# Who rounds a projected side, who takes its remainder, and where these steps stand in an attention loop

## The edit

A side's first bfloat16 piece is made by ScalarE straight from the bank, with the bias added in the same operation. VectorE then takes bank plus bias minus that piece in one operation, from PSUM; before, VectorE wrote bank plus bias, ScalarE cast that, and GpSimd (in start-up VectorE) subtracted. The second cast (ScalarE) and the second remainder (GpSimd) stay. Rows are rounded by VectorE instead of ScalarE in the loop. The places of sides, values, row turns and one output step move, and TensorE's masks are those of the second head of four instead of the last.

```diff
-TURN_AT = [[13, 16], [11, 19], [11, 19]]
-SIDE_AT = [22, 27, 32, 37]
+TURN_AT = [[13, 17], [11, 20], [11, 20]]
+SIDE_AT = [23, 30, 38, 42]
-V_AT = [25, 30]
+V_AT = [27, 34]
-OUT_AT = [5, 13]
+OUT_AT = [5, 14]
-HIGH_AT, LOW_AT, SIDE_BIAS_AT, V_BIAS_AT = 1, 1, 1, 1
-CAST_AT, REST_AT, CAST2_AT, REST2_AT = 2, 4, 5, 8
+HIGH_AT, LOW_AT, V_BIAS_AT = 1, 2, 2
+CAST_AT, REST_AT, CAST2_AT, REST2_AT = 1, 3, 5, 12
-ON_PE = 3
+ON_PE = 1
...
-        def first_rest(eng, s, m):
-            full = qk_full[:, s % NFULL, :]
-            eng.wait_ge(cast1, s + 1)
-            eng.tensor_tensor(full, full, parts[:, 0, m, :], ALU.subtract).then_inc(rest1, 1)
...
         def second_rest(eng, s, m):
-            eng.wait_ge(rest1, s + 1)
+            eng.wait_ge(qk_out, s + 1)
             eng.wait_ge(cast2, s + 1)
...
# GpSimd
                             if c == (at + REST2_AT) // 4:
                                 second_rest(pool, (b + 1) * NT + n, SIDES[n])
-                            if c == (at + REST_AT) // 4:
-                                first_rest(pool, (b + 1) * NT + n, SIDES[n])
...
# ScalarE
-            def cast_first(s, m, b, first=False):
-                act.wait_ge(qk_out, s + 1)
+            def cast_first(s, m, b, bank, first=False):
+                act.wait_ge(qk_proj, s + 1)
...
-                act.activation(parts[:, 0, m, :], qk_full[:, s % NFULL, :], ACT.Copy).then_inc(cast1, 1)
+                act.activation(parts[:, 0, m, :], bank[:, :], ACT.Identity, bias=b_qk[:, m:m + 1]).then_inc(cast1, 1)
...
-                        for c in range(NC):
-                            if u == TURN_AT[b][c] + HIGH_AT:
-                                round_xT(b + 1, c, bank_m)
...
# VectorE
+            def round_xT(n, c, bank):
+                dve.wait_ge(x_turned, NC * n + c + 1)
+                dve.wait_ge(shifted_x, n)
+                dve.wait_ge(qk_proj, NT * n)
+                dve.wait_ge(v_proj, NV * n)
+                dve.tensor_copy(xT_high[:, c, :], bank[:, :]).then_inc(xT_rounded, 1)
...
-            def side_bias(s, m, bank):
-                dve.wait_ge(qk_proj, s + 1)
+            def first_rest(s, m, bank):
+                dve.wait_ge(cast1, s + 1)
...
-                dve.tensor_scalar(qk_full[:, s % NFULL, :], bank[:, :], b_qk[:, m:m + 1], None, ALU.add).then_inc(qk_out, 1)
+                dve.scalar_tensor_tensor(out=qk_rest[:, s % NFULL, :], in0=bank[:, :], scalar=b_qk[:, m:m + 1],
+                                         in1=parts[:, 0, m, :], op0=ALU.add, op1=ALU.subtract).then_inc(qk_out, 1)
```

More of the change, by code:

```diff
@@ L135, in rotate_then_attend_then_feed_forward @@
         bank_ctx_t = bank_c[:, HALF:2 * HALF]
-        qk_full = sb("qk_full", [P, NFULL, S])
+        qk_rest = sb("qk_rest", [P, NFULL, S])
         xT_low = sb("xT_low", [P, NC, S], F32R)
@@ L272, in rotate_then_attend_then_feed_forward @@
         cast1 = sem("cast1")
-        rest1 = sem("rest1")
         cast2 = sem("cast2")
@@ L350, in pool_masks @@
             blk, j, q = unit(u)
-            return b * POOL_MASKS + 3 * blk + j + 1 - 3 * FIRST_ON_PE
+            return b * POOL_MASKS + 3 * blk + j + 1 - (j > ON_PE) - 3 * FIRST_ON_PE
         def by_dve(u):
@@ L428, in store_parts @@
                               parts[:, part, m:m + 1, :].broadcast_to([P, n, S])).then_inc(stored[i], 16)
-        def first_rest(eng, s, m):
-            full = qk_full[:, s % NFULL, :]
-            eng.wait_ge(cast1, s + 1)
-            eng.tensor_tensor(full, full, parts[:, 0, m, :], ALU.subtract).then_inc(rest1, 1)
         def second_rest(eng, s, m):
-            eng.wait_ge(rest1, s + 1)
+            eng.wait_ge(qk_out, s + 1)
             eng.wait_ge(cast2, s + 1)
-            eng.tensor_tensor(parts[:, 2, m, :], qk_full[:, s % NFULL, :], parts[:, 1, m, :], ALU.subtract).then_inc(rest2, 1)
+            eng.tensor_tensor(parts[:, 2, m, :], qk_rest[:, s % NFULL, :], parts[:, 1, m, :], ALU.subtract).then_inc(rest2, 1)
         @block.sync
@@ L696, in _, with round_first @@
             masks(0, 0, NT)
[L698 to L705, removed]
+            def round_first(c, bank):
+                act.wait_ge(x_turned, c + 1)
+                act.wait_ge(row_done, 2)
+                act.wait_ge(normed, NT)
                 act.activation(xT_high[:, c, :], bank[:, :], ACT.Copy).then_inc(xT_rounded, 1)
-            def cast_first(s, m, b, first=False):
-                act.wait_ge(qk_out, s + 1)
+            def cast_first(s, m, b, bank, first=False):
+                act.wait_ge(qk_proj, s + 1)
                 if s == NT * b and not first:
@@ L713, in cast_first @@
                         act.wait_ge(stored[i], stored_before(b))
-                act.activation(parts[:, 0, m, :], qk_full[:, s % NFULL, :], ACT.Copy).then_inc(cast1, 1)
+                act.activation(parts[:, 0, m, :], bank[:, :], ACT.Identity, bias=b_qk[:, m:m + 1]).then_inc(cast1, 1)
             def cast_second(s, m):
-                act.wait_ge(rest1, s + 1)
-                act.activation(parts[:, 1, m, :], qk_full[:, s % NFULL, :], ACT.Copy).then_inc(cast2, 1)
+                act.wait_ge(qk_out, s + 1)
+                act.activation(parts[:, 1, m, :], qk_rest[:, s % NFULL, :], ACT.Copy).then_inc(cast2, 1)
             for c in range(NC):
-                round_xT(0, c, pair[c])
+                round_first(c, pair[c])
+            act.wait_ge(wscaled, 1)
+            cast_first(0, SIDES[0], 0, bank_e[0], first=True)
             for n, m in enumerate(SIDES):
-                cast_first(n, m, 0, first=True)
+                if n + 1 < NT:
+                    cast_first(n + 1, SIDES[n + 1], 0, bank_e[n + 1], first=True)
                 cast_second(n, m)
@@ L794, in batch @@
                             if u == at + CAST_AT:
-                                cast_first(s, SIDES[n], b + 1)
+                                cast_first(s, SIDES[n], b + 1, bank_m)
             for b in range(B):
@@ L1233, in _ @@
             dve.tensor_tensor(w_v_parts[:, 1, :, :], w_v[:, :, :], w_v_parts[:, 0, :, :], ALU.subtract).then_inc(w_split, 1)
-            side_bias(0, SIDES[0], bank_e[0])
+            first_rest(0, SIDES[0], bank_e[0])
             for n, m in enumerate(SIDES):
-                first_rest(dve, n, m)
                 if n + 1 < NT:
-                    side_bias(n + 1, SIDES[n + 1], bank_e[n + 1])
+                    first_rest(n + 1, SIDES[n + 1], bank_e[n + 1])
                 second_rest(dve, n, m)
@@ L1341, in batch @@
                         aggregate(0, TILES - NT)
+                    if not last and u - HIGH_AT in TURN_AT[b]:
+                        round_xT(b + 1, TURN_AT[b].index(u - HIGH_AT), bank_m)
                     if not last and u - LOW_AT in TURN_AT[b]:
                         split_xT(b + 1, TURN_AT[b].index(u - LOW_AT), bank_m)
-                    if not last and u - SIDE_BIAS_AT in SIDE_AT:
-                        n = SIDE_AT.index(u - SIDE_BIAS_AT)
-                        side_bias((b + 1) * NT + n, SIDES[n], bank_m)
+                    if not last and u - REST_AT in SIDE_AT:
+                        n = SIDE_AT.index(u - REST_AT)
+                        first_rest((b + 1) * NT + n, SIDES[n], bank_m)
                     if not last and u - V_BIAS_AT in V_AT:
```

## What the kernel has to compute

```python
x = rotate(x, theta, phi)
x = layernorm(x) * (1 + scale(t)) + shift(t)
q, k, v = x @ Wq + bq, x @ Wk + bk, x @ Wv + bv      # 16 heads of 16
p = softmax(where(mask, -inf, q @ k.T / 4 + bias))   # bias: 4 x 16 x 512 x 512, float32
x = x + (p @ v) @ Wo + bo
return x + gelu2(layernorm(x) * g2 + beta2) @ W1 ... @ W2
```

## Baseline

| what | before |
|---|---|
| time, median of 3 runs | 496.72 us (496.55 to 496.83) |
| profiled execution | 497.98 us |
| its span | 496.2 us |
| TensorE (matmul) busy | 437.1 us, 88% |
| ScalarE busy | 356.9 us, 72% |
| VectorE busy | 345.2 us, 70% |
| GpSimd busy | 293.9 us, 59% |
| mean granted clock of TensorE | 0.983 |

### Profiler output for the unedited kernel

The page is one execution under the profiler, slowest core; times in us unless marked ns, Lnnn a source line. Parts: engine busy times, 40 slices in busy tenths (PEclk is TensorE's granted clock), DMA queues, the critical chain, the costliest instruction groups (busy, mean ns, idle before and its releaser), DMA issues.

```text
span 496.2 us, 9812 instructions
## 1 busy us (share of the span) xinstructions
PE 437.1 (88%) x3262; PEld 316.0 (64%) x3262; DVE 345.2 (70%) x959; ACT 356.9 (72%) x614; POOL 293.9 (59%) x245
## 2 busy tenths in 40 slices
PE   2694979999979998898999989988999789999997
PEld 1361647665656675566667656666676677888885
DVE  5688765777857867867776788779898656364542
ACT  5377976789877768988767899877999663627170
POOL 0292472799998079999906999987585341010000
PEclk9995899999999999999999999999999999999999
DMA  7989985769996556999765699998870200000001
GB/s 245 354 289 242 313 253 158 232 208 333 370 283 205 197 158 220 358 344 314 233 238 154 214 327 327 311 302 277 261 278 2 96 0 22 21 23 21 22 21 44
DMA packets 71302, 102.56 MB, mean 207 GB/s; under 512 B 4566, under 2 KB 37846, under 8 KB 71254
## 3 DMA queue, kind: packets, MB, share of 16 engines
q1 hardware_dynamic: 71250, 101.96, 65.0%
q10 hardware_dynamic: 4, 0.00, 0.0%
HBM read 87.26 MB, written 14.68 MB: 205 GB/s over the span
## 4 chain that ended last, share of the span: by engine, by line
PE 45%; POOL 22%; ACT 10%; DVE 9%; issue 8%; DMA 3%; SPq 2%; DVEq 0%; ACTq 0%; POOLq 0%
POOL ring L550 12%; PE bank_t L957 10%; PE bank_c L968 7%; PE bank_t L1062 6%; PE bank_s L942 5%; ACT scores L733 4%; POOL scores L575 2%; PE bank_m L997 2%; PE bank_c L1078 2%; PE bank_m L1078 2%; DVE scores L1269 2%; DMA probs<-in_x 2%; PE bank_m L886 2%; PE bank_m L876 2%; PE bank_s L1062 2%
## 5 line engine op out<-in xcount | busy, mean ns | idle before, releaser
L733 ACT ACTIVATE scores<-scores,row_low 128x512 f32<-128x512 f32 x256 | 177.5, 720 | 49.6 <-DVE row_low L1269 47.6
L1269 DVE CUSTOM_DVE_ANT_0 scores<-bank_s,ring 128x512 f32<-128x512 f32 x256 | 169.3, 684 | 55.5 <-PE bank_s L947 25.8
L550 POOL TENSOR_TENSOR ring<-ring,mask_add 128x1024 f32<-128x1024 f32 x90 | 193.3, 2148 | 0.0
L957 PE MATMUL bank_t<-cst,scores 128*128 128x128 f32 x1024 | 155.7, 275 | 7.0 <-ACT scores L733 3.2
L957 PEld LDWEIGHTS bank_t<-cst,scores 128*128 128x128 f32 x1024 | 125.8, 142 | 44.8 <-issue 10.1
L942 PE MATMUL bank_s<-stack_k,stack_q 96*128 96x512 bf16 x256 | 100.1, 391 | 21.3 <-DVE row_low L1269 16.5
L742 ACT ACTIVATE probs<-bank_t 128x512 f32<-128x512 f32 x160 | 93.6, 585 | 6.6 <-PE bank_t L957 6.6
L1279 DVE COPY probs<-bank_t 128x512 f32<-128x512 f32 x96 | 65.8, 686 | 0.5 <-PE bank_t L957 0.5
L968 PE MATMUL bank_c<-probs,V 128*32 128x256 f32 x1024 | 63.1, 388 | 1.5 <-issue 1.5
L942 PEld LDWEIGHTS bank_s<-stack_k,stack_q 96*128 96x128 bf16 x256 | 25.1, 98 | 49.9 <-DVE row_low L1269 31.6
L968 PEld LDWEIGHTS bank_c<-probs,V 128*32 128x32 f32 x1024 | 30.6, 111 | 24.2 <-issue 8.0
(11 more groups left out here) (150 smaller groups left out, 590.9 us busy)
## 6 DMA issues: line engine op xcount, KB each, us to landing
ring<-in_fside_Bx16xSxS SPq DMA_DIRECT2D x128, 512.0 KB, 6.3
stack_q<-term_rows SPq DMA_DIRECT2D x16, 384.0 KB, 4.1
stack_k<-term_rows SPq DMA_DIRECT2D x16, 384.0 KB, 6.0
term_rows<-parts SPq DMA_DIRECT2D x14, 384.0 KB, 5.5
term_rows<-parts SPq DMA_DIRECT2D x14, 256.0 KB, 5.2
term_rows<-parts SPq DMA_DIRECT2D x18, 128.0 KB, 5.0
probs<-in_x SPq DMA_DIRECT2D x4, 512.0 KB, 10.4
w_raw<-in_L_cond_W SPq DMA_DIRECT2D x2, 1024.0 KB, 6.5
```

The costliest lines, as they stand in the source:

```text
L550: pool.tensor_tensor(src, src, mask_add[:, bass.ds(b * NT + q, 2), :], ALU.add).then_inc(masked, 1)
L733: act.activation(scores[:, u % NSC, :], scores[:, u % NSC, :], ACT.Exp, scale=-1.0, bias=row_low[:, u % NSC:u % NSC + 1]).then_inc(exped, 1)
L957: mm = pe.transpose(t_bank(b, u)[:, P * k:P * k + P], scores[:, u % NSC, P * k:P * k + P], ident)
L1269: dve.tensor_tensor_reduce(out=scores[:, u % NSC, :], in0=s_bank(b, u)[:, :], in1=ring[:, slot_of(b, c), u % 4 // 2, u % 2, :], scale=-1.0 ...
```

## Measured

The edit saved 5.1% of the run time.

The changed kernel took 471.82 us (median of 4 runs, 471.30 to 472.35); the kernel before took 496.77 us beside it. The ratio is 0.9492 (95% interval 0.9472 to 0.9513), 24.9 us less. The profiled execution has a span of 470.1 us.

What follows compares the result with a forecast made beforehand. The prediction took GpSimd's masks, late from an in-order queue, to set the pace in stretches of the attention batches, no engine being full throughout; 6.5 us from GpSimd plus 4 us from VectorE's waits gave 486 us, 8 in 10 for 476 to 495.

Steps and rivals of the forecast that it cites:

- GpSimd's term: Attention batches: GpSimd relieved of 12 subtractions, its stretches on the chain shrink by at most 8%; 6.5 us taken.
- the term of VectorE's waits: Attention batches: of VectorE's 26.6 us of waits, most overlap with a busy TensorE; 4 us taken as reaching the end.
- The 25 us windows: Two attention stretches before the change: GpSimd busy 24.75 and 25.00 of 25 us, ScalarE 22.87 and 23.17.
- 22 us against 39 in the others: GpSimd's stretches on the chain that ended last: some 39, 39 and 22 us in the three batches.
- took nothing for the start-up: Start-up loses four VectorE operations, but the chain there runs through a transfer and GpSimd; no gain counted.
- 12.3 us of its waits: VectorE's waits for ScalarE in the kernel before, to end with the six roundings of rows moved to VectorE.
- The way to slower: VectorE waits for ScalarE's cast at 12 sides, bank held: adds 21 us, about 499 us; slower given 0.11.

## Review

### Why the prediction was right in direction and too small

The forecast was 486 us (476 to 495), from a gain of 10.5 us; the kernel took 471.82 us against 496.77 us. In steps, each measured with the ones before it made: TensorE's masks at the second head 1.9 us, VectorE's and ScalarE's part of the side 6.5 us, GpSimd's queue 14.6 us, the places 2.5 us; together 25.5 us for the 24.9 us measured in runs side by side. Of the 15 us between 10.5 and 25.5, GpSimd's term lacked 8.1, the term of VectorE's waits 5.0 (with the places) and the masks, which had no term, 1.9.

**The main cause was foreseen: GpSimd's early step in an in-order queue.** Before the change GpSimd's queue held, between its mask additions, a subtraction that waited for a side's first cast; the masks behind it came late and held up VectorE. Putting only such a step back into the changed kernel, its result unused, cost 18.9 us (490.76 us). The same step 8 units later in the queue cost 2.7 us (474.52 us). So the early wait is the cost, and of the 14.0 us of work at most 2.7. With the sides, rows and values at the places of before, the changed kernel took 474.32 us, and with GpSimd's queue of before as well 488.95 us: the price was 14.6 us.

**The step that failed is the size: "ScalarE's own load would let them shrink by at most 8%; I take 6.5 us in all."** The stretches meant are those, some 100 us in three batches, in which the chain that ended last ran through GpSimd. GpSimd's queue measured 14.6 us. Two things were wrong in the step. The 25 us windows showed ScalarE where it was fullest (92%); over five blocks (a block is 8 units of the loop) of the second batch, in which the masks ran late, the kernel before had it busy for 43.78 of 50.49 us, 87%. In the two kernels that differ in GpSimd's queue alone the same blocks took 51.77 and 46.34 us, 10.5% less, and at the end TensorE was the fullest engine, with 97%. And each batch's loss was counted from where the chain entered GpSimd. In the second batch the block that lies for the most part ahead of that point gave 1.33 of the 5.4 us (12.03 to 10.70 us). In the third batch the forecast counted 22 us against 39 in the others, but the three batches gave 5.5, 5.4 and 4.9 us.

**TensorE's masks were not priced.** Two of TensorE's eight score products in a block carry a mask product. With the last head of four, these stood on both sides of the long products with V, and VectorE waited 1.11 us for the second; with the second head 0.68 us, which made a block without side work 8.00 us long in place of 8.43. In the kernel before, this alone gave 1.9 us (495.46 us), since GpSimd was then the limit: such a block of the second batch even went from 8.43 to 9.10 us, and GpSimd's mask addition rose from 12% to 15% of the chain that ended last. Taken back from the changed kernel it cost 7.5 us (479.28 us). A sum of terms priced one by one cannot show that: two limits lay over the same blocks, and most of the masks' gain came only with GpSimd's limit gone.

**VectorE's waits: the size was near, a reason was wrong.** Taken as 4 us, the part of VectorE and ScalarE measured 6.5 us. Of it 2.1 us lie ahead of the first products with V (61.02 to 58.92 us), where the forecast took nothing for the start-up. Part of that may be chance: kernels with the same start-up reach these products between 58.92 and 60.30 us, and from before to the full change they came 1.1 us earlier. From the first block's products with V to the last block's this part gave 4.5 us, and GpSimd's queue 15.8 us. Moving the roundings of rows to VectorE was to end 12.3 us of its waits. With ScalarE rounding again, and the remainder a unit later than before, the wait was 3.4 us and the kernel took 468.51 us: this part of the change costs 3.3 us.

**The way to slower did not come.** VectorE was to wait at 12 sides for ScalarE's cast, 21 us in all. In the changed kernel's attention batches no such wait shows; with the places of before it is 0.6 us in two. The cast stands two units ahead of the remainder, and by then it is done. In start-up VectorE did wait for the cast, 5.0 us in two, and the first products with V came no later for it.

The Trainium skill, Perfetto Trace Analysis, section Identifying the Most-Contended Engine, says to find the engine with the highest occupancy and work on it first. By the whole span that was not GpSimd here, with 59% the lowest of the four engines in the profile before; yet its queue held 14.6 us. The Trainium skill, Perfetto Trace Analysis, section Optimization Strategy, says that the contended engine may change over the kernel; the trace agrees, with GpSimd busy for 24.75 and 25.00 us of two stretches of 25 us. The Trainium skill, Perfetto Trace Analysis, section Optimizing GPSIMD Operations, prefers other engines since GpSimd is slower; the trace agrees on the duration (1.16 us for GpSimd's subtraction, 0.745 us for VectorE's operation from PSUM), but the work alone was worth at most 2.7 us.

### What to carry to other kernels

In an in-order queue that feeds others, ask of each wait what the engine has in hand when it begins. GpSimd's largest group of waits, that for ScalarE at the sides, sums to 43.7 us after the change and 47.1 us before, so the length of the waiting tells little; the same step cost 18.9 us early in the queue and 2.7 us eight units later. A step that depends on a late result goes behind the work that others need next. Where two engines limit the same stretch, try the changes together before either is dismissed: the place of TensorE's masks gave 1.9 us alone and 7.5 us with GpSimd's limit gone.

### What was not expected of the hardware

VectorE's operation with three inputs (bank plus bias minus the cast piece) took 0.745 us at the median, the two-input addition that it replaces 0.749 us: the extra SBUF operand cost nothing that shows. GpSimd's subtraction of 128x512 took 1.162 us at the median with a float32 result and 1.164 us with a bfloat16 one, so the halved output did not make it faster.
